# A vision-transformer tower: embedding and its norm computed with dimensions on partitions

## What was changed

The embedded tokens are now built with dimensions on partitions in three slots of 197 columns: slot b holds dimensions 0 to 127 of image b, and slot 2 holds dimensions 128 to 191 of image 0 on partitions 0 to 63 and of image 1 on partitions 64 to 127. The constants are laid out in the same way (SLOTS = 3; BHALF are the two halves of the partitions; DB = 64). The transposes xt1 and their two evacuations are gone, since xl already has the layout that the group matmuls and v1 need. The token rows that the residual needs are made by transposing tokT (tok). v1 now runs at the next pass's end of the first core, ahead of the embedding.

```diff
-            def embed(B, b, maxima):
-                if B.e:
-                    k, ps = begin(B, f"emb_{b}")
-                for T in range(2):
-                    for ch in range(CH):
-                        if B.e:
-                            last = nc.tensor.matmul(ps[0:ROWS[T], T * D:(T + 1) * D],
-                                                    xin[:, b, ch, COLS[T]], wm[:, ch, :],
-                        if maxima is not None and (T, ch) in EMBED_MAXIMA:
-                            for_maxima(maxima, EMBED_MAXIMA.index((T, ch)))
+            def embed(B, half):
+                k, ps = begin(B, f"emb_{half}")
+                for ch in range(CH):
+                    if half == 0:
+                        last = nc.tensor.matmul(ps[:, 0:W].rearrange("p (b s) -> p b s", b=IMGS), wm[:, ch, 0:P],
+                                                xin[:, :, ch, :], start=ch == 0, stop=ch == CH - 1)
+                    else:
+                        for b in range(IMGS):
+                            last = nc.tensor.matmul(ps[BHALF[b], 0:S], wm[:, ch, P:D], xin[:, b, ch, :],
                                                     start=ch == 0, stop=ch == CH - 1)
...
+            def token_rows(B):
+                for T, R in enumerate(ROWS):
+                    k, ps = begin(B, f"tok_{T}")
+                    for b in range(IMGS):
+                        nc.tensor.transpose(ps[0:R, b * D:b * D + P], tokT[:, b, COLS[T]], ident)
+                    nc.tensor.transpose(by_image(ps[0:R, 0:IMGS * D])[:, :, P:D], tokT[:, IMGS, COLS[T]],
+                                        by_image(ident)).then_inc(full[k], 1)
...
             whole_core(B, 0, ...)
+                if B.a:
+                    values_1(B)
                 if B.e:
-                    embed(B, 0, None)
+                    embed(B, 0)
                 if B.a:
-                    embed(B, 1, maxima_2)
+                    for_maxima(maxima_2, 0)
+                    for_maxima(maxima_2, 1)
+                if B.e:
+                    embed(B, 1)
+                if B.a:
+                    for_maxima(maxima_2, 2)
+                    for_maxima(maxima_2, 3)
...
             whole_core(B, 1, ...)
-                if B.a:
-                    values_1(B)
                 if B.e:
-                    transposed(B, "xt1", xl, ...)
+                    token_rows(B)
+                    groups_1(B, (0,))
                 if B.c2:
                     transposed(B, "at", att, lambda n: None)
                 if B.e:
-                    groups(B, 0, (0,))
+                    groups_1(B, (1,))
                 if B.c2:
                     rows_times(B, "proj", aT, [proj_w[:, 0, :], proj_w[:, 1, :]])
                 if B.e:
-                    groups(B, 0, (1, 2))
+                    groups_1(B, (2,))
```

v1 multiplies per tile of rows two blocks of 128 columns (one for each image) and one block of 128 columns for the last 64 dimensions of both images; it has 6 matmuls in place of 8. The group matmul g1_2 becomes two matmuls of 197 columns in place of one of 394. On VectorE:

```diff
-            def embedding(B, b):
-                add_rows(B, "emb", b, tok_next, lambda n, T, R: pos_bias[0:R, T, :])
-                for T in range(2):
-                    n, R = 2 * b + T, ROWS[T]
-                    nc.vector.bn_stats(bst1[0:R, n, :], tok_next[0:R, n, :]).then_inc(bst1_done, 1)
+            def embedding(B, half):
+                if half == 0:
+                    nc.vector.tensor_tensor(tokT[:, 0:IMGS, :], work[k][:, 0:W]..., pos_bias[:, 0:IMGS, :], ALU.add)
+                else:
+                    nc.vector.tensor_tensor(tokT[:, IMGS, :], work[k][:, 0:S], pos_bias[:, IMGS, :], ALU.add)
+                for slot in (range(IMGS), (IMGS,))[half]:
+                    nc.vector.bn_stats(bst1[:, slot, :], tokT[:, slot, :]).then_inc(bst1_done, 1)
```

More of the change, by code:

```diff
@@ L49 @@
 W = IMGS * S
+SLOTS = IMGS + 1
+BHALF = [slice(DB * b, DB * (b + 1)) for b in range(IMGS)]
 PARTS = 3
@@ L209, in vit_tower @@
         e_img = sb("e_img", [P, 2, IMGS])
-        mean_img = sb("mean_img", [P, IMGS])
+        mean_img = sb("mean_img", [P, SLOTS])
         var_sum = sb("var_sum", [P, IMGS])
[L212 to L217, removed]
+        var_img = sb("var_img", [P, SLOTS])
+        rstd_img = sb("rstd_img", [P, SLOTS])
+        xd = xg = sb("xd_xg", [P, SLOTS, S])
+        xw = xl = sb("xw_xl", [P, SLOTS, S])
+        xT2 = [sb(f"xT2{k}", [P, IMGS, S]) for k in "AB"]
         aT = [sb(f"aT{k}", [P, IMGS, S]) for k in "AB"]
@@ L430, in body @@
                         pool.wait_ge(h1_done, IMGS * (i + 1))
+                    k, count = B.last("tok_1")
+                    pool.wait_ge(read[k], count)
                     nc.gpsimd.tensor_tensor(tok[:], tok_next[:], c("bv1").unsqueeze(1).broadcast_to((P, NT, D)),
@@ L445, in body @@
                 if B.e:
[L447 to L454, removed]
@@ L455, in body @@
-                    pool.wait_ge(varimg_done, i + 3)
-                    nc.gpsimd.tensor_tensor(rstd_img[:], var_img[:], minus_half[:, 0:IMGS],
+                    pool.wait_ge(meanimg_done, 2 * (i + 3))
+                    nc.gpsimd.tensor_tensor(xd[:], tokT[:], mean_img[:].unsqueeze(2).broadcast_to((P, SLOTS, S)),
+                                            ALU.subtract).then_inc(xd_done, 1)
+                    if B.a:
+                        k, count = B.job("v1_1")
+                        pool.wait_ge(read[k], count)
@@ L457, in body @@
+                    pool.wait_ge(xd_done, i + 3)
+                    nc.gpsimd.tensor_tensor(xw[:], xd[:], lnw, ALU.mult).then_inc(xw_done, 1)
+                    pool.wait_ge(varimg_done, SLOTS * (i + 3))
+                    nc.gpsimd.tensor_tensor(rstd_img[:], var_img[:], minus_half[:, 0:SLOTS],
                                             ALU.pow).then_inc(rstdimg_done, 1)
                     pool.wait_ge(rstdimg_done, i + 3)
[L459 to L463, removed]
@@ L464, in body @@
-                    for b in range(IMGS):
-                        pool.wait_ge(xg_done, IMGS * (i + 2) + b + 1)
-                        nc.gpsimd.tensor_tensor(image(xl, b), image(xg, b), lnb, ALU.add).then_inc(xl_done, 1)
+                    pool.wait_ge(xw_done, i + 3)
+                    nc.gpsimd.tensor_tensor(xg[:], xw[:], rstd_img[:].unsqueeze(2).broadcast_to((P, SLOTS, S)),
+                                            ALU.mult).then_inc(xg_done, 1)
+                    pool.wait_ge(xg_done, i + 3)
@@ L467, in body @@
+                    for at, to in ((0, IMGS), (IMGS, SLOTS)):
+                        nc.gpsimd.tensor_tensor(xl[:, at:to, :], xg[:, at:to, :], lnb[:, at:to, :],
+                                                ALU.add).then_inc(xl_done, 1)
                     split(B, 0, i + 2, (0,))
@@ L548, in values, with values_1 @@
                     last.then_inc(read[k], 1)
+            def values_1(B):
+                for T, R in enumerate(ROWS):
+                    k, n = B.job(f"v1_{T}")
+                    act.wait_ge(full[k], n)
+                    nc.scalar.copy(val[0][0:R, T::2, :, 0:DH],
+                                   work[k][0:R, 0:IMGS * D].rearrange("p (b h d) -> p b h d", b=IMGS, h=HEADS)
+                                   ).then_inc(read[k], 1)
+            def token_rows(B):
+                if B.a:
+                    act.wait_ge(tok_kept, B.i + 2)
+                for T, R in enumerate(ROWS):
+                    k, n = B.job(f"tok_{T}")
+                    act.wait_ge(full[k], n)
+                    nc.scalar.copy(tok_next[0:R, T::2, :],
+                                   work[k][0:R, 0:IMGS * D].rearrange("p (b d) -> p b d", b=IMGS)
+                                   ).then_inc(read[k], 1)
             def row_norm(k, src, dst, ready, u, done):
@@ L596, in body @@
                     max_rows(B, 0, i + 1)
-                    values(B, 0)
                 if B.e:
-                    evacuate(B, "xt1", xT[0])
+                    token_rows(B)
+                    high_parts(B, 0, i + 2, (0,))
                 if B.c2:
@@ L602, in body @@
                 if B.e:
-                    high_parts(B, 0, i + 2, (0, 1, 2))
+                    high_parts(B, 0, i + 2, (1, 2))
                 if B.c1:
@@ L747, in embedded_images @@
                     dve.wait_ge(var_full, i + 3)
-                    nc.vector.tensor_reduce(var_sum[:], mx_bank[0][:, VAR:VAR + 2 * IMGS].rearrange("p (t b) -> p b t", t=2),
+                    nc.vector.tensor_reduce(var_sum[:], mx_bank[0][:, VAR:VAR + 2 * IMGS].rearrange("p (k b) -> p b k", k=2),
                                             AX.X, ALU.add).then_inc(var_read, 1)
                     dve.wait_ge(var_read, i + 3)
-                    nc.vector.tensor_scalar(var_img[:], var_sum[:], LN_EPS, None, ALU.add).then_inc(varimg_done, 1)
+                    nc.vector.tensor_scalar(var_img[:, 0:IMGS], var_sum[:], LN_EPS, None, ALU.add).then_inc(varimg_done, 1)
+                    for b in range(IMGS):
+                        nc.vector.tensor_scalar(var_img[BHALF[b], IMGS:SLOTS], var_sum[BHALF[b], b:b + 1],
+                                                LN_EPS, None, ALU.add).then_inc(varimg_done, 1)
```

(120 more changed lines are left out.)

53 lines of the change are left out of this document (28 added, 25 removed), and 13 rows, old and new, of the table JOBS.

## The computation

```python
patches = images.reshape(n, 196, 768)
tokens = einsum('npi,di->npd', patches, W_map) + b_map
tokens = concatenate([cls, tokens], axis=1) + positional_embeddings
mean, var = tokens.mean((-2, -1)), tokens.var((-2, -1))
x = (tokens - mean) / sqrt(var + 1e-5) * ln_w + ln_b        # ln_w, ln_b are 197 x 192
q, k, v = x @ blocks(Wq) + bq, x @ blocks(Wk) + bk, x @ blocks(Wv) + bv
h = tokens + attention(q, k, v)
# then h + attention_2(layernorm(h)), then + ffn(layernorm(h))
```

## The kernel as it stood

| | before |
|---|---|
| time, median of 3 (lowest, highest) | 4141.23 us (4140.54, 4141.41) |
| profiled execution, and its span | 4141.26 us, 4139.5 us |
| PE busy | 3933.4 us, 95% |
| PE weight loads busy | 2930.8 us, 71% |
| DVE busy | 2940.1 us, 71% |
| ACT busy | 2421.3 us, 58% |
| POOL busy | 2102.2 us, 51% |
| chain that ended last: PE, DVE, ACT | 70%, 16%, 6% |

### Its profile

One profiled execution on the slowest core, in us unless ns is written; L12 is line 12 of the kernel. 1 busy time (PEld: TensorE's weight loads), 2 busy tenths in 40 slices (PEclk: granted clock), 3 DMA queues, 4 the chain that ended last, 5 costly groups with the idle time before them and its releaser, 6 DMA issues.

```text
span 4139.5 us, 114659 instructions
## 1 busy us (share of the span) xinstructions
PE 3933.4 (95%) x37000; PEld 2930.8 (71%) x37000; DVE 2940.1 (71%) x8927; ACT 2421.3 (58%) x4545; POOL 2102.2 (51%) x2759
## 2 busy tenths in 40 slices
PE   5999999999999999999999999999999999999986
PEld 4677777777777777777777777777777777777764
DVE  4677777777777777777777777777777777777762
ACT  1465666566566566566566556556556566666653
POOL 3454554554555555555555555555555555555532
PEclk8999999999999999999999999999999999999997
DMA  3435445445545545545544544544554554554431
GB/s 100 85 78 91 85 74 91 87 71 91 88 71 90 84 78 88 81 82 86 82 83 84 83 84 82 84 86 80 84 88 80 82 89 80 80 89 83 78 51 28
DMA packets 384895, 337.44 MB, mean 82 GB/s; under 512 B 51792, under 2 KB 376528, under 8 KB 376528
## 3 DMA queue, kind: packets, MB, share of 16 engines
q1 hardware_dynamic: 384848, 336.83, 48.3%
HBM read 81.23 MB, written 19.37 MB: 24 GB/s over the span
## 4 chain that ended last, share of the span: by engine, by line
PE 70%; DVE 16%; ACT 6%; issue 4%; POOL 3%; DVEq 0%; DMA 0%; SPq 0%; POOLq 0%; ACTq 0%
PE sc_bank L1039 12%; PE mx_bank L897 12%; PE av_bank L956 10%; PE sc_bank L941 8%; DVE maxes L654 7%; PE work L1000 6%; PE sc_bank L1011 4%; PE work L967 3%; PE sc_bank L987 3%; ACT xn L554 3%; PE work L1011 3%; PE work L1149 3%; PE sc_bank L1022 2%; PE sc_bank L1000 2%; POOL rstd L405 2%
## 5 line engine op out<-in xcount | busy, mean ns | idle before, releaser
L654 DVE TENSOR_REDUCE maxes<-mx_bank 128x2 f32<-128x394 f32 (+1 forms) x3072 | 1648.0, 561 | 598.5 <-PE mx_bank L897 582.5
L514 ACT ACTIVATE probs<-sc_bank 128x788 f32<-128x788 f32 (+1 forms) x1536 | 1202.4, 822 | 387.7 <-PE sc_bank L941 366.5
L897 PE MATMUL mx_bank<-stack_k,stack_q 96*128 96x197 bf16 (+1 forms) x6144 | 1023.3, 253 | 49.4 <-DVE maxes L654 20.9
L897 PEld LDWEIGHTS mx_bank<-stack_k,stack_q 96*128 96x128 bf16 (+1 forms) x6144 | 525.8, 107 | 431.2 <-DVE maxes L654 245.2
L941 PE MATMUL sc_bank<-stack_q,stack_k 99*128 99x197 bf16 (+1 forms) x6144 | 809.0, 249 | 6.8 <-DMA stack_q<-mparts 3.7
L388 POOL TENSOR_TENSOR parts<-rest,ones 128x394 bf16<-128x394 f32 x384 | 324.0, 844 | 926.2 <-DVE rest L697 926.2
L956 PE MATMUL av_bank<-probs,val 128*32 128x197 f32 x12288 | 672.1, 336 | 1.4 <-ACT probs L514 1.4
L941 PEld LDWEIGHTS sc_bank<-stack_q,stack_k 99*128 99x128 bf16 (+1 forms) x6144 | 565.2, 105 | 44.5 <-issue 16.3
L1039 PE MATMUL sc_bank<-const,xin 128*128 128x192 f32 (+1 forms) x3072 | 543.3, 327 | 0.8 <-DVE down_b L644 0.7
L1039 PEld LDWEIGHTS sc_bank<-const,xin 128*128 128x128 f32 (+1 forms) x3072 | 455.1, 166 | 28.3 <-issue 1.3
L956 PEld LDWEIGHTS av_bank<-probs,val 128*32 128x32 f32 x12288 | 320.9, 109 | 178.1 <-issue 61.4
(11 more groups left out here) (141 smaller groups left out, 6216.5 us busy)
## 6 DMA issues: line engine op xcount, KB each, us to landing
xin<-x_dram SPq DMA_DIRECT2D x64, 1182.0 KB, 5.1
stack_q<-parts SPq DMA_DIRECT2D x768, 98.5 KB, 3.7
stack_k<-parts SPq DMA_DIRECT2D x768, 98.5 KB, 4.9
stack_q<-parts SPq DMA_DIRECT2D x768, 49.2 KB, 4.3
stack_k<-parts SPq DMA_DIRECT2D x768, 49.2 KB, 2.3
out_dram<-res SPq DMA_DIRECT2D x64, 192.0 KB
out_dram<-res SPq DMA_DIRECT2D x64, 103.5 KB
const<-const_dram SPq DMA_DIRECT2D x1, 3683.0 KB, 11.8
```

The source lines that it names most:

```text
L514: nc.scalar.activation(probs[0:R, q % 2, T, :, :].rearrange("p (k h) s -> p k h s", k=2), sc_bank[T][0:R, :, 0:2 * S].rearrange("p k (h s) ...
L654: nc.vector.tensor_reduce(maxes[0:ROWS[T], 2 * b + T, h:h + 2], mx_bank[step % 2][0:ROWS[T], 0:2 * S].rearrange("p (h s) -> p h s", h=2), ...
L897: last = nc.tensor.matmul(mx_bank[step % 2][0:ROWS[T], h * S:(h + 1) * S], part(stack_q[s], KS, h0 + h, b, COLS[T]), part(stack_k[s], KS, ...
```

## Timing with the edit

About level: a run takes 0.23% less time than it did.

| | before | after |
|---|---|---|
| time, median (lowest, highest), 9 runs each | 4140.54 us (4138.62, 4141.45) | 4129.98 us (4129.25, 4136.10) |
| ratio, 95% interval | | 0.9977 (0.9967 to 0.9987) |
| profiled execution's span | 4139.5 us | 4134.3 us |
| PE busy | 3933.4 us, 95% | 3861.9 us, 93% |
| DVE busy | 2940.1 us, 71% | 2965.5 us, 72% |

The change makes the kernel faster by 10.6 us, 0.2%, where 68 us were forecast (from the 4141.23 us of the first three runs). The profiled execution of after was the slowest of its nine (4136.10 us), so its spans sit some 6 us above the median; in a single pass that is 0.1 us.

What follows compares the result with a forecast made beforehand. The prediction took TensorE, busy 95% of the span, as the bound. Per pass 0.3 + 0.9 - 0.2 = 1.0 to 1.1 us, times 64 about 68 us, gave 4073 us, range 4030 to 4118 us.

Steps and rivals of the forecast that it cites:

- the 24 matmuls of the embedding: Embedding on TensorE: about 7.9 us falls to 4.0 us plus 2.0 to 2.4 us if the 64-wide pairs overlap.
- the stretch up to the transposes of xn: From the embedding's start to xn's transposes: ends only 0.2 to 0.5 us earlier, the moved values product filling part.
- the stretch behind the second core: After the second attention core: the projection starts nearly 1 us earlier, counted as 0.9 us a pass gained.
- three to five additional VectorE operations between maxima: VectorE, between the score maxima: the added small operations cost perhaps 0.2 us a pass.
- The rival named in the forecast: Embedding's 64-wide pairs do not overlap, second half takes 4.0 us, kernel ends near 4170 us; slower by over 0.2%: 0.11.
- The fall in TensorE's work: TensorE's work per pass of the loop: falls by some 1.7 to 2.1 us, not all of it gained.

## Review

### Why the prediction was wrong

The main cause of the small result: of the time that TensorE won by the new layout, 1.0 us in each of 64 passes was lost to five additional operations of VectorE on one or two columns each, needed because the last 64 dimensions of both images share a slot. They stand between the reductions of score maxima that TensorE waits for in the second attention core. With these five left out the kernel took 4064.3 us against the change's 4130.0, which is 1.03 us a pass; the kernel before, given five like them, went from 4139.5 to 4187.6 us.

Point by point:

- That the 24 matmuls of the embedding would fall from 7.9 us to about 6.0 to 6.4, with the 64-wide pairs overlapping: right. They take 7.80 us before, and 3.98 and 2.16 us after.
- That the stretch up to the transposes of xn would end only 0.2 to 0.5 us earlier: right. Over 31 passes it is 1.33 us longer by the values moved forward and 1.61 us shorter behind, 0.28 us net. TensorE arrives at 2033.59 and needs the last of the normalised rows at 2033.87, which end at 2033.69, so an embedding faster by more than some 0.2 us would now wait for them.
- That the stretch behind the second core gives about 0.9 us: right, with 0.81 us (1.26 less up to the transposes ft, 0.45 more behind them). From the projection to the last normalised row it is 8.09 us before and after; the group matmul that no longer fills this time turned into a wait.
- That three to five additional VectorE operations between maxima cost "perhaps 0.2 us": this step failed. They cost 1.0 us a pass by the medians and 1.12 us in the profiled execution, five times as much. Net 0.28 + 0.81 - 1.12 leaves nothing of a pass in the middle, which takes 62.4 us in both kernels. What is shorter in the profiled execution is the start: its first three passes, while the pipeline fills, take 140.0 us where they took 146.4 (from one sum for the image means to the next). The changed kernel's other executions were some 6 us shorter than the profiled one, and the median gained 10.6 us in all. With 1.0 in place of 0.2 the forecast's own sum would have been 0.2 us a pass, 13 us.

The sizing failed in three ways, all readable in the profile of before. VectorE's operations on 69 or 128 partitions by two columns took 0.16 to 0.17 us each (mean 160 and 170 ns); five are 0.8 us, not 0.2. None of it is hidden behind the means: VectorE's share of 71% is an average, and from the reduction of the means on it worked 3.87 us without a gap, on small operations, one of 0.61 us that splits numbers for the score matmuls, and five maxima of 0.5 us. TensorE already waited for it there (timeline of PE, before):

```profile
2050.63 0.36 PE L897 MATMUL mx_bank<-stack_k,stack_q 96*69 96x197 bf16 x2 [0.18 <-DVE maxes L654]
```

VectorE's idle 0.74 us came only behind that work, too late to help. And the two-bank rotation of the maxima gives TensorE two steps of lead, so a burst of work in one place cannot be spread. At the variances there was no room either. One operation there that the change leaves as it is, on 128 by 2 elements, was held by a GpSimd instruction in 62 of 64 passes (574 ns on average in the kernel before, 184 ns where it wasn't held), and with it the chain from the reduction of the variances to the next maximum took 0.68 us. With 0.33 us more in it TensorE lost 0.34 us.

The range (4030 to 4118 us) allowed for two thirds of the gain to be lost but not for all of it. The rival named in the forecast, pairs that don't overlap, did not occur; its 4170 us don't follow from its own terms either, since 1.5 us lost less 0.9 us won is 0.6 us a pass and 4180 us. The fall in TensorE's work was also added up 0.1 us too high (1.6 to 2.0 us by its terms, where it says 1.7 to 2.1), which the sum of the forecast doesn't use.

Place counts beside the amount. With the two copies of the mean at a step where VectorE idles, and nothing else changed, the kernel took 4090.4 us, and with the two half operations of the variance moved to idle time as well 4086.9 us, 53 us less than before, with the whole computation kept. Of the 0.62 us a pass that moving the copies gave, 0.36 us is their place, and 0.27 us comes from a side effect: GpSimd starts later for them, and so no longer holds the operation at the variances (read from the trace; no run tried this alone). Moving the half operations gave nothing in the timelines of TensorE. Against the kernel without the five these kernels still lose 22.6 us or more. In the timelines most of it lies at the means, 0.42 us a pass: three operations on the deviations stand there in place of two, and the splitting operation follows 0.12 us later.

Not tried: the values of layer one left behind the second core in the new layout. Their input lies in a buffer that GpSimd overwrites ahead of that point, so it would need another buffer, and how much moving them forward brought by itself stays open. By the trace they fill 1.33 us in which TensorE would otherwise have come to the transposes ahead of the normalised rows; no run shows it.

### What to carry to other kernels

When a change takes work from the busiest engine, price every small operation that it adds to the engine feeding it by the row of the smallest operation of its kind, and ask at that very place whether the busy engine already waits there: in this kernel 0.75 us of them cost 0.75 us a pass. An operation that is not needed at once belongs in a gap that the timeline shows: the same two copies at another step gave 0.62 us a pass, of which 0.36 us is about their own length (0.33). Where a gain is larger than the length of what was moved, look for what else moved with it; here it was a GpSimd instruction. Between two stages, count as gain only what shortens the latency chain, since a matmul moved out of a hole leaves the hole.

### What the runs showed of the hardware

- A VectorE operation on SBUF data can be held until the GpSimd instruction beside it ends. In the changed kernel TENSOR_SCALAR on 128x2 elements took 551 ns on average, and in 62 of 64 passes it ended 23 to 26 ns behind GpSimd's multiplication (ends 2048.29 and 2048.26 in one of them); it took 184 ns when the two met differently, by no change of its own but by a copy moved a few steps. The Trainium skill, SBUF — State Buffer, Who interferes with whom, says that VectorE and GpSimd share a pair of ports as an exclusive lock, held for the whole instruction, and that tensor_scalar can be among the operations that take it; these rows agree.
- Not every form is held. TENSOR_SCALAR on 64x1 elements took 151 ns on average in the 62 cases where it ran wholly inside such a GpSimd multiplication (the kernel before with five operations added), and 139 ns in the others. TENSOR_TENSOR on 128x4 elements with both inputs in SBUF was held like the 128x2 form: 467 ns on average in the changed kernel, ending 17 to 20 ns behind a GpSimd instruction in 62 of 64 passes.
- Matmuls into the two halves of the output partitions overlap nearly fully in float32: 24 records of 197 columns in 2.23 us, against 3.98 for as many columns on all 128 output partitions.
- Size hardly matters for the smallest VectorE operations: 64x1 took 143 to 172 ns, 128x2 160 to 185 ns where nothing held it (means of groups).
